# Half of one matmul term moved from TensorE to VectorE in a two-layer gated convolution on eight cores

## Chip, cores and metric

The kernel runs on the 8 cores of one Trainium2 chip. Each core works on its own share of the input and exchanges nothing with the others. The metric is the device time of the slowest core in microseconds (us). PE or TensorE is the matrix engine (PEld its weight loads), DVE or VectorE, ACT or ScalarE and POOL or GpSimd the others, and SP issues the transfers. SBUF is the memory on the chip, PSUM the accumulators of TensorE.

## What is computed

`x` is (4, 1024, 32, 32) in f32. Two layers follow one another, each `x = x + effm(gn(x))`. `gn` normalises over groups of 32 channels. In `effm`, with `gx` the normalised input of one group of 32 channels:

```python
x_h, x_w = mean(gx, axis=3), mean(gx, axis=2)          # rows and columns
x_h, x_w = w_hw @ x_h + b_hw, w_hw @ x_w + b_hw
gate = gx * sigmoid(x_h) * sigmoid(x_w)
x1   = (gate - mu) * rsqrt(var + EPS) * gn_w + gn_b
br1  = prelu(conv3x3(gx, w_b1) + b_b1) + gx
br2  = prelu(conv3x3_dilated(gx, w_b2) + b_b2) + gx
x2   = w_cat @ concat(br1, br2) + b_cat
x11, x21 = softmax(mean(x1)), softmax(mean(x2))        # over the 32 channels
weights  = x11 . x2 + x21 . x1                         # one value per pixel
out  = gx * sigmoid(weights)
```

`gx` stands in `br1` and `br2`, so `weights` has a term in `gx` itself, with one factor per channel. This is the gx term.

## The kernel before

One image is 128 partitions (4 groups of 32 channels) by 1024 pixels in f32, 512 KB. A core has 4 such images and 2 layers, so 8 instances, called images 0 to 7 here; image n+4 is image n in the second layer. Nothing goes back to main memory between the layers.

For one image:

- GpSimd writes the normalised `gx` (L386). ScalarE writes its upper f16 part and GpSimd the rest (L524, L398, tile `hl`). The SP queue copies these 16 times into shifted blocks (`rep`, L299), about 2.2 MB for an image.
- TensorE does both convolutions as 144 matmuls of 32 output columns and 512 pixels (L950), into `zps[0]` and `zps[1]`.
- ScalarE makes the sloped branch of each prelu (L559), VectorE the prelu with its sum over the pixels (L806, `prelu1` and `prelu2`, tiles `pre[0]` and `pre[1]`).
- VectorE adds the two branches (`sum_second`, L860, signals `pre_c`). TensorE makes the logits from the sums (`mean_x2`, L974). VectorE takes them out of PSUM, transposes and reduces them (L834, L837, L839), ScalarE makes the exponents (L571, L572), VectorE the factor u (L844, L847).
- GpSimd and VectorE make the gate (`gate_columns`, L423, and `gate_rows`, L828), ScalarE its squares, GpSimd its factors (L433 to L444).
- VectorE adds u times the gate to the branches (`sum_gate`, L869, tile `wsum`).
- TensorE sums over the channels into `wps`: first the gx term from `hl` (`weights_gx`, L1027, three matmuls for each half of the 1024 pixels: upper part by upper and lower factor, lower part by upper factor), then `wsum` in f32 (`weights`, L1038, two matmuls in the program, four in the trace). `constants` (L1015) adds up a constant.
- ScalarE takes tanh of `wps` (L594), VectorE forms the new x (`update`, L877 in layer 0, L882 in layer 1).

The order on each engine is written out by hand as a prologue, one list of stages for rounds 1 to 6 and an epilogue (`run_steps`, L128). A stage has an offset: `(prelu2, -1)` in round n works on image n-1. On VectorE a round is prelu2, branch_sums, mean, sum_second, logits, row_sums, variance, softmax, sum_gate of image n-1 (the statistics of image n+2), then prelu1 of n, column_sums, gate_rows of n+1 and update of n-1. On TensorE it is the first sixth of image n's convolutions, statistics and `mean_x2` of n-1 between further parts, `weights_gx` of n-1, `fourth`, `constants` and `weights` of n-1, and `fifth` (the last third, which ends the second convolution of n). On GpSimd a round is gate_columns of n+1 (L423, waits for `pre_c` of n-1), deviation (L378, a power of two columns; L380), normalise (L386) and low (L398) of n+2, then the gate's factors. Rounds are counted here from the start of prelu2 on VectorE.

The engines meet through semaphores; `need(eng, name, n)` waits until stage `name` has signalled for image n. `bases` is signalled by the last instruction of `setup_bases` (L727), the one-time setup of the factors. The last image (7) keeps its weights in `zps[0]` and does not form `wsum`.

Of the kernel before, what the change touches and what calls it, by code (L numbers as in the profile page):

```python
# [32 lines left out]
LAST = LAYERS * TILES - 1  # L33
# [16 lines left out]
HALF = NPIX // 2  # L50
# [93 lines left out]
def build(nc, x_in, par_in, hw_in, cat_in, out):  # L144
    with ExitStack() as ctx:
        def sb(name, shape, dt=F32):
            return ctx.enter_context(nc.sbuf_tensor(name, shape, dt))

        def psum(name, shape):
            return ctx.enter_context(nc.psum_tensor(name, shape, F32))  # L150
# [3 lines left out]
        def sem(name):  # L154
            if name not in sems:
                sems[name] = ctx.enter_context(nc.semaphore(name))
            return sems[name]
# [7 lines left out]
                for name in ("scale", "unscale", "bias", "slope_b", "v", "vs", "ratio")}  # L165
        single = {name: sb(name, [P, LAYERS])
                  for name in ("negbmax", "e11", "e11sum", "x11", "k0", "half_b_hw", "gn_w_n", "gn_w_v", "v12",
                               "least_v", "size_v", "small_v", "v_base", "vs_base", "vs_base_r", "whole_v",
                               "per_share", "half_tanh")}

        def col(name, la, k=None):

            return single[name][:, la:la + 1] if k is None else pair[name][:, la, k:k + 1]
# [11 lines left out]
        v_blk = sb("v_blk", [P, LAYERS, P])  # L185
# [14 lines left out]
        gx = [sb(f"gx{i}", [P, NPIX]) for i in range(4)]  # L200
# [5 lines left out]
        pre = [sb(f"pre{k}", [P, NPIX]) for k in range(2)]  # L206
        wsum = sb("wsum", [P, NPIX])
# [13 lines left out]
        def sm(name, n, width=1):  # L221
            if name not in SM:
                SM[name] = (sum(w for _, w in SM.values()), width)
            at, w = SM[name]
            assert at + w <= 48
            return small[:, n.n % 4, at:at + w]
# [5 lines left out]
        wps = psum("wps", [P, NPIX])  # L232
# [7 lines left out]
        def weights_bank(n):  # L240

            return zps[0] if n.n == LAST else wps
# [4 lines left out]
        def need(eng, name, n, per=1):  # L247

            if n.live:
                eng.wait_ge(sem(name), n.done(per))  # L250
# [367 lines left out]
        def _(dve):  # L618
            v = nc.vector
            chain = [0]  # L620

            def then(ins):

                chain[0] += 1
                ins.then_inc(sem("setup_dve"), 1)
                dve.wait_ge(sem("setup_dve"), chain[0])
# [35 lines left out]
            def power_of_two(bound, largest):  # L662


                then(v.tensor_scalar(bound, largest, 2.0 ** -20, None, ALU.max))
                then(v.tensor_scalar(bound.bitcast(I32), bound.bitcast(I32), 0x7F800000, None, ALU.bitwise_and))
# [34 lines left out]
            def setup_bases(n):  # L701

                p2_cat = p2[:, 2 * LAYERS:3 * LAYERS]
                least, size, small_v, base, vs_base, vs_base_r, whole_v, per_share = (
                    single[name][:] for name in ("least_v", "size_v", "small_v", "v_base", "vs_base", "vs_base_r",
                                                 "whole_v", "per_share"))
                dve.wait_ge(sem("v12"), 1)
                power_of_two(p2_cat, wps[:, LARGEST_CAT])  # L710
                v.tensor_scalar(least, p2_cat, 2.0 ** -44, None, ALU.mult)
                v.reciprocal(per_share, p2_cat)
                v.tensor_scalar(single["half_tanh"][:], p2_cat, 2.0 ** -14 / GX, None, ALU.mult)
                then(v.tensor_copy(v_cat, wps[:, SHARES].rearrange("p (l k) -> p l k", k=2)))
                v.tensor_scalar(per_share, per_share, 2.0 ** 13, None, ALU.mult)
                v.scalar_tensor_tensor(size, v_cat[:, :, 0], -1.0, v_cat[:, :, 0], ALU.mult, ALU.max)
                v.tensor_tensor(vs, v_cat, unscale, ALU.mult)
                then(v.tensor_tensor(whole_v, v_cat[:, :, 0], v_cat[:, :, 1], ALU.add))
                v.tensor_tensor(single["v12"][:], whole_v, per_share, ALU.mult)
                then(v.tensor_tensor(small_v, size, least, ALU.is_lt))  # L720
                then(v.scalar_tensor_tensor(small_v, small_v, 2.0, least, ALU.mult, ALU.mult))
                then(v.tensor_tensor(base, v_cat[:, :, 0], small_v, ALU.add))
                then(v.tensor_tensor(vs_base, base, unscale[:, :, 0], ALU.mult))
                then(v.reciprocal(vs_base_r, vs_base))
                v.tensor_tensor(single["gn_w_v"][:], single["gn_w_n"][:], vs_base_r, ALU.mult)
                v.tensor_tensor(ratio[:, :, 1], vs[:, :, 1], vs_base_r, ALU.mult)
                v.scalar_tensor_tensor(base, vs_base, float(GX), per_share, ALU.mult, ALU.mult).then_inc(sem("bases"), 1)  # L727

            def setup_low_blocks(n):

                dve.wait_ge(sem("bases"), 1)
                dve.wait_ge(sem("v12_blk"), 2 * LAYERS)
                v.tensor_tensor(v12_lo[:], v12_blk[:], v12_hi[:], ALU.subtract).then_inc(sem("consts"), 1)
# [121 lines left out]
            def sum_second(n, parts=None):  # L855

                need(dve, "pre1", n)
                for count, at in parts or n.parts:
                    dve.wait_ge(sem("pre2"), count)
                    v.scalar_tensor_tensor(pre[1][:, at], pre[1][:, at], col("ratio", n.layer, 1), pre[0][:, at], ALU.mult,  # L860
                                           ALU.add).then_inc(sem("pre_c"), 1)

            def sum_gate(n):

                need(dve, "u", n)
                need(dve, "pre_c", n)
                need(dve, "gate", n)
                need(dve, "w", n - 1)
                v.scalar_tensor_tensor(wsum[:], gate[n.parity][:], sm("u", n), pre[1][:], ALU.mult,  # L869
                                       ALU.add).then_inc(sem("wsum"), 1)  # L870

            def update(n, parts=None):
# [7 lines left out]
                for count, at in parts or n.parts:  # L880
# [7 lines left out]
                       (variance, 2), (largest_cat, 0), (row_sums, 3), (setup_shares, 0), (column_sums, 1),  # L888
                       (column_sums, 2), (mean, 3), (gate_rows, 0), (prelu1, 0),
                       (setup_bases, 0), (variance, 3), (gate_rows, 1), (prelu2, 0), (setup_low_blocks, 0)],  # L890
                      [(prelu2, -1), (branch_sums, -1), (mean, 2), (sum_second, -1), (logits, -1),
                       (row_sums, 2), (variance, 2), (softmax, -1), (sum_gate, -1), (prelu1, 0),
                       (column_sums, 2), (gate_rows, 1), (update, -1)],
                      [(prelu2, -1), (branch_sums, -1), (sum_second, -1), (logits, -1),
                       (softmax, -1), (sum_gate, -1), (prelu1, 0), (update, -1),
                       (half(prelu2, 0), 0), (branch_sums, 0), (half(prelu2, 1), 0), (half(sum_second, 0), 0),
                       (logits, 0), (half(sum_second, 1), 0), (softmax, 0), (gate_weights, 0),
# [3 lines left out]
        def _(pe):  # L901
            t = nc.tensor
# [114 lines left out]
            def weights_gx(n):  # L1017

                if n.n == 0:
                    pe.wait_ge(sem("consts"), 1)  # L1020
                need(pe, "pre1" if n.n == LAST else "xnew", n if n.n == LAST else n - 1)
                passes = ((0, v12_hi), (0, v12_lo), (1, v12_hi))
                for half in range(2):
                    at = slice(half * HALF, (half + 1) * HALF)
                    for p, (part, w) in enumerate(passes):
                        rows = hl[n.n % HLS][:, part].rearrange("p (h w) -> p h w", w=PITCH)
                        ins = t.matmul(weights_bank(n)[:, at], w[:, n.layer],  # L1027
                                       rows[:, half * HROWS:(half + 1) * HROWS, 0:W], start=(p == 0), stop=False)
                ins.then_inc(sem("wgx"), 1)

            def weights(n):

                if n.n == 0:
                    pe.wait_ge(sem("v_blk"), LAYERS)
                need(pe, "wsum", n)
                for half in range(2):
                    at = slice(half * HALF, (half + 1) * HALF)
                    ins = t.matmul(wps[:, at], v_blk[:, n.layer], wsum[:, at], start=False, stop=True)  # L1038
                ins.then_inc(sem("w"), 1)

            def last_convs(n, parts=None):
# [5 lines left out]
            def last_weights(n, parts=None):  # L1047

                pe.wait_ge(sem("u_blk"), 1)
                for _, at in parts or n.parts:  # L1050
                    t.matmul(weights_bank(n)[:, at], u_blk[:], gate[n.parity][:, at], start=False, stop=True).then_inc(sem("w"), 1)
# [63 lines left out]
```

## Time and profile before

| | |
|---|---|
| median of 2 runs | 146.03 us (145.89 to 146.16) |
| profiled execution | 145.46 us |
| its span on the slowest core (core 5) | 143.4 us |
| spans of the eight cores | 141.9 to 143.4 us |
| PE busy | 124.9 us, 87% of the span |
| DVE busy | 112.4 us, 78% |
| POOL busy | 96.0 us, 67% |
| ACT busy | 81.1 us, 57% |

The span goes from a core's first instruction to its last; the time of an execution has some 2 us around it. A share of busy time is a mean over stages with different limits: the rows further down, by round and by instruction, tell more than it does.

### The profile page before, as it was taken

The numbers are of one execution on the slowest core, as the hardware profiler recorded it, in microseconds if no ns is written. First come the engines' busy times: TensorE is split into PE (matmuls) and PEld (weight loads), VectorE is DVE, ScalarE is ACT, GpSimd is POOL, SyncE is SP. The second block draws the span as 40 slices with busy tenths as digits, with TensorE's granted clock in tenths as the row PEclk, the third lists the DMA queues.
The fourth block names the chain that finished last, engine by engine and source line by source line (L and its number), as shares of the span: only waits on it lengthen the run. The fifth ranks groups of instructions, "written<-read, shape, count | busy, mean of one in ns | idle before, by whom it ended". The sixth has DMA issues, their size and how long they took to land.

```text
span 143.4 us, 3872 instructions; the slowest of 8 cores (141.9 to 143.4 us)
## 1 busy us (share of the span) xinstructions
PE 124.9 (87%) x1442; PEld 66.0 (46%) x1442; DVE 112.4 (78%) x224; ACT 81.1 (57%) x149; POOL 96.0 (67%) x173
## 2 busy tenths in 40 slices
PE   0139999999996989988999999999999999799850
PEld 0129998565443445434544544454444445244420
DVE  0579999779818999998799799999997956736830
ACT  5323359352446659554955875566746635655562
POOL 7750679995899986996999389959986953200000
PEclk9999999999999999999999999999999999999998
DMA  4995998997987076959973968379759960030303
GB/s 139 213 329 180 218 211 186 220 216 175 215 197 169 0 179 151 211 113 218 213 144 82 218 136 180 73 165 216 163 133 212 220 191 6 0 151 0 146 0 146
DMA packets 12130, 22.71 MB, mean 158 GB/s; under 512 B 2256, under 2 KB 4560, under 8 KB 12112
## 3 DMA queue, kind: packets, MB, share of 16 engines
q1 hardware_dynamic: 12112, 22.47, 64.6%
q8 instruction: 11, 0.18, 0.6%
q14 instruction: 7, 0.06, 0.2%
HBM read 2.96 MB, written 2.10 MB: 35 GB/s over the span
## 4 chain that ended last, share of the span: by engine, by line
PE 68%; DVE 10%; issue 6%; ACT 5%; DMA 5%; POOL 3%; SPq 1%; DVEq 0%; POOLq 0%; ACTq 0%
PE zps L950 37%; PE zps L909 9%; PE wps L1038 8%; DMA xin<-x_in 5%; PE wps L1027 5%; ACT slope L559 2%; PE hps L974 2%; DVE pre L860 2%; DVE pre L806 2%; PE hps L989 2%; PE hps L1015 1%; PE sps L1005 1%; DVE xs L751 1%; PE hps L997 1%; DVE xin L882 1%
## 5 line engine op out<-in xcount | busy, mean ns | idle before, releaser
L950 PE MATMUL zps<-rep,whi 128*32 128x512 f16 (+1 forms) x768 | 64.8, 385 | 1.0 <-issue 1.0
L950 PE MATMUL zps<-rep,wlo 128*32 128x512 f16 (+1 forms) x384 | 38.0, 383 | 0.0
L950 PEld LDWEIGHTS zps<-rep,whi 128*32 128x32 f16 (+1 forms) x768 | 20.6, 95 | 28.4 <-issue 9.6
L559 ACT ACTIVATE slope<-zps,slope_b,par 128x1024 f32<-128x1024 f32 (+1 forms) x17 | 19.5, 1147 | 14.2 <-PE zps L950 14.2
L806 DVE SCALAR_TENSOR_TENSOR pre<-zps,bias,slope 128x1024 f32<-128x1024 f32 (+1 forms) x17 | 20.7, 1217 | 5.9 <-ACT slope L559 5.8
L423 POOL TENSOR_TENSOR gate<-gx,colp 128x1024 f32<-128x1024 f32 x8 | 19.8, 2473 | 6.2 <-DVE pre L860 5.9
L828 DVE SCALAR_TENSOR_TENSOR gate<-thw,gate 128x1024 f32<-128x1024 f32 x8 | 14.8, 1854 | 0.8 <-POOL gate L423 0.8
L378 POOL TENSOR_TENSOR small<-small,nums 128x2 f32<-128x2 f32 x8 | 9.6, 1196 | 8.1 <-DVE small L788 8.1
L398 POOL TENSOR_TENSOR hl<-gx,hl 128x1024 f16<-128x1024 f32 x7 | 14.4, 2064 | 0.8 <-ACT hl L524 0.2
L1038 PE MATMUL wps<-wsum,v_blk 128*128 128x512 f32 x28 | 13.7, 613 | 0.0
L950 PEld LDWEIGHTS zps<-rep,wlo 128*32 128x32 f16 (+1 forms) x384 | 10.3, 96 | 7.2
L909 PE MATMUL zps<-ones_all 128*128 128x128 f32 x88 | 13.1, 313 | 0.0
L909 PEld LDWEIGHTS zps<-ones_all 128*128 128x128 f32 x88 | 12.3, 225 | 0.0
L550 ACT ACTIVATE junk<-gate,small 128x1024 bf16<-128x1024 f32 x8 | 9.1, 1143 | 5.3 <-POOL small L428 5.3
L594 ACT ACTIVATE wps<-wps,small,half_tanh 128x1024 f32<-128x1024 f32 x7 | 8.2, 1177 | 6.7 <-PE wps L1038 6.7
L860 DVE SCALAR_TENSOR_TENSOR pre<-pre,ratio 128x1024 f32<-128x1024 f32 (+1 forms) x9 | 10.5, 1162 | 0.0
L989 PE MATMUL hps<-small,mean_blk 128*128 128x1 f32 x16 | 3.4, 280 | 8.0 <-DVE small L747 7.5
L869 DVE SCALAR_TENSOR_TENSOR wsum<-gate,small,pre 128x1024 f32<-128x1024 f32 x7 | 9.9, 1420 | 0.2
L524 ACT ACTIVATE hl<-xin,small 128x1024 f16<-128x1024 f32 x4 | 5.0, 1239 | 8.7 <-POOL small L380 8.7
L433 POOL TENSOR_TENSOR small<-small,nums 128x1 f32<-128x1 f32 x8 | 7.4, 924 | 3.6 <-ACT junk L550 3.5
L1027 PE MATMUL wps<-hl,v_hi 128*128 128x512 f16 x28 | 9.5, 379 | 0.0
L543 ACT ACTIVATE thw<-sps,half_b_hw,small 128x64 f32<-128x64 f32 x8 | 3.2, 403 | 8.6 <-PE sps L1005 7.1
(155 smaller groups left out, 216.4 us busy)
## 6 DMA issues: line engine op xcount, KB each, us to landing
rep<-hl SPq DMA_DIRECT2D x64, 136.0 KB, 2.9
rep<-hl SPq DMA_DIRECT2D x32, 131.8 KB, 2.6
rep<-hl SPq DMA_DIRECT2D x32, 127.5 KB, 3.1
xin<-x_in SPq DMA_DIRECT2D x3, 512.0 KB, 8.5
out<-xin SPq DMA_DIRECT2D x3, 512.0 KB, 3.3
xin<-x_in SPq DMA_DIRECT2D x2, 256.0 KB, 3.5
w_cat<-cat_in SPq DMA_DIRECT2D x1, 512.0 KB, 9.5
out<-xin SPq DMA_DIRECT2D x2, 256.0 KB, 2.1
```

The lines of the kernel that those rows point to most:

```text
L378: g.tensor_tensor(sm("rs", n, 2), sm("veps", n, 2), nums[:, 0:2], ALU.pow).then_inc(sem("rs"), 1)
L398: g.tensor_tensor(dst[:, 1, :, 0:W], img(gx[n.n % 4][:]), dst[:, 0, :, 0:W], ALU.subtract).then_inc(sem("l"), 1)
L423: g.tensor_tensor(img(gate1[n.parity][:]), img(gx[n.n % 4][:]), cols, ALU.mult).then_inc(sem("gate1"), 1)
L559: a.activation(slope[k][:, at], zps[k][:, at], ACT.Identity, bias=col("slope_b", la, k), scale=vec[f"a_b{k + 1}"][la]).then_inc(sem(f"slop ...
L806: v.scalar_tensor_tensor(pre[k][:, at], zps[k][:, at], col("bias", n.layer, k), slope[k][:, at], ALU.add, ALU.max, accum_out=sums[:, i:i + ...
L828: v.scalar_tensor_tensor(img(gate[n.parity][:]), rows, 1.0, img(gate1[n.parity][:]), ALU.add, ALU.mult, accum_out=sm("gsum", n)).then_inc( ...
L860: v.scalar_tensor_tensor(pre[1][:, at], pre[1][:, at], col("ratio", n.layer, 1), pre[0][:, at], ALU.mult, ALU.add).then_inc(sem("pre_c"), 1)
L869: v.scalar_tensor_tensor(wsum[:], gate[n.parity][:], sm("u", n), pre[1][:], ALU.mult, ALU.add).then_inc(sem("wsum"), 1)
L909: t.matmul(bank[:, HALF:HALF + P], ones_all[:], ones_all[:], start=True, stop=True)
L950: ins = t.matmul(zps[k][g * CG:(g + 1) * CG, half * HALF:(half + 1) * HALF], w[0:used, la, k, d, :], rows, start=(d == 0 and p == 0), stop ...
L1027: ins = t.matmul(weights_bank(n)[:, at], w[:, n.layer], rows[:, half * HROWS:(half + 1) * HROWS, 0:W], start=(p == 0), stop=False)
L1038: ins = t.matmul(wps[:, at], v_blk[:, n.layer], wsum[:, at], start=False, stop=True)
```

## The change

`sum_gx`, a new stage on VectorE, multiplies the first 512 pixels of `gx` by a factor per channel and adds them to `pre[1]`, after sum_second and before logits, for images 0 to 6. The factor is v12 divided by v_base, since TensorE multiplies everything in `wsum` by v_base later. Setup makes that factor with two instructions on two columns, after a wait for `bases`. `weights_gx` does only the second half of the pixels for these images, and the first matmul of `weights` now starts the accumulation of the first half. The last image is done as before.

```diff
+                dve.wait_ge(sem("bases"), 1)
+                then(v.reciprocal(single["v12_base"][:], base))
+                then(v.tensor_tensor(single["v12_base"][:], single["v12_base"][:], single["v12"][:], ALU.mult))
...
+            def sum_gx(n):
+
+                need(dve, "pre_c", n)
+                need(dve, "gx", n)
+                at = slice(0, HALF)
+                v.scalar_tensor_tensor(pre[1][:, at], gx[n.n % 4][:, at], col("v12_base", n.layer), pre[1][:, at], ALU.mult,
+                                       ALU.add).then_inc(sem("pre_gx"), 1)
...
             def sum_gate(n):
...
+                need(dve, "pre_gx", n)
                 v.scalar_tensor_tensor(wsum[:], gate[n.parity][:], sm("u", n), pre[1][:], ALU.mult,
                                        ALU.add).then_inc(sem("wsum"), 1)
...
-                      [(prelu2, -1), (branch_sums, -1), (mean, 2), (sum_second, -1), (logits, -1),
+                      [(prelu2, -1), (branch_sums, -1), (mean, 2), (sum_second, -1), (sum_gx, -1), (logits, -1),
...
-                      [(prelu2, -1), (branch_sums, -1), (sum_second, -1), (logits, -1),
+                      [(prelu2, -1), (branch_sums, -1), (sum_second, -1), (sum_gx, -1), (logits, -1),
...
-                for half in range(2):
+                for half in range(0 if n.n == LAST else 1, 2):
                     at = slice(half * HALF, (half + 1) * HALF)
...
-                    ins = t.matmul(wps[:, at], v_blk[:, n.layer], wsum[:, at], start=False, stop=True)
+                    ins = t.matmul(wps[:, at], v_blk[:, n.layer], wsum[:, at], start=(half == 0), stop=True)
```

## Rows read from the trace of the kernel before

**Rows 1.** Windows: length, busy us (instructions) PE, PEld, DVE, ACT, POOL; clock; DMA.

```profile
51.77:65.34 13.57, 12.46 (x150) 5.76 (x154) 12.90 (x23) 8.88 (x16) 11.51 (x19) 1.00 0.75 171
...
93.10:106.52 13.42, 13.42 (x167) 6.28 (x168) 12.92 (x19) 8.87 (x16) 11.44 (x19) 1.00 0.73 166
```

**Rows 2.** Chain that ended last, core 5: start us, us, what.

```profile
63.92 0.97 issue
...
84.10 1.32 PE wps L1027 x6
...
87.14 1.82 PE wps L1038 x4
...
113.42 1.82 PE wps L1038 x4
...
125.26 0.38 PE hps L1015 x2
```

**Rows 3.** Timeline, VectorE, round 4: start us, us, line, shapes, [idle before].

```profile
79.78 1.28 DVE L806 SCALAR_TENSOR_TENSOR pre<-zps,bias,slope 128x1024 f32<-128x1024 f32 x1 [1.26 <-ACT slope L559]
...
81.45 1.28 DVE L860 SCALAR_TENSOR_TENSOR pre<-pre,ratio 128x1024 f32<-128x1024 f32 x1
...
84.98 1.38 DVE L869 SCALAR_TENSOR_TENSOR wsum<-gate,small,pre 128x1024 f32<-128x1024 f32 x1
...
89.38 2.39 DVE L828 SCALAR_TENSOR_TENSOR gate<-thw,gate 128x1024 f32<-128x1024 f32 x1
...
91.71 1.27 DVE L877 SCALAR_TENSOR_TENSOR xmid<-wps,small,gx 128x1024 f32<-128x1024 f32 x1
...
93.10 1.28 DVE L806 SCALAR_TENSOR_TENSOR pre<-zps,bias,slope 128x1024 f32<-128x1024 f32 x1
```

**Rows 4.** Timeline, VectorE, setup and the first sum_second.

```profile
33.94 0.16 DVE L723 TENSOR_TENSOR vs_base<-v_base,unscale 128x2 f32<-128x2 f32 x1
34.14 0.17 DVE L724 RECIPROCAL vs_base_r<-vs_base 128x2 f32<-128x2 f32 x1
...
36.05 1.28 DVE L806 SCALAR_TENSOR_TENSOR pre<-zps,bias,slope 128x1024 f32<-128x1024 f32 x1 [0.20 <-ACT slope L559]
...
37.69 1.27 DVE L860 SCALAR_TENSOR_TENSOR pre<-pre,ratio 128x1024 f32<-128x1024 f32 x1
```

**Rows 5.** Timeline, VectorE, L860 on half an image and the next instruction.

```profile
133.13 0.75 DVE L860 SCALAR_TENSOR_TENSOR pre<-pre,ratio 128x512 f32<-128x512 f32 x1
133.80 0.25 DVE L834 TENSOR_SCALAR lrep<-hps,par 128x32 f32<-128x32 f32 x1
```

**Rows 6.** Timeline, VectorE, L869 in rounds 3 and 6.

```profile
71.41 1.28 DVE L869 SCALAR_TENSOR_TENSOR wsum<-gate,small,pre 128x1024 f32<-128x1024 f32 x1
...
111.19 1.82 DVE L869 SCALAR_TENSOR_TENSOR wsum<-gate,small,pre 128x1024 f32<-128x1024 f32 x1
```

**Rows 7.** Timeline, GpSimd, rounds 3 and 4.

```profile
71.07 0.70 POOL L378 TENSOR_TENSOR small<-small,nums 128x2 f32<-128x2 f32 x1 [0.24 <-DVE small L788]
71.85 0.89 POOL L380 TENSOR_TENSOR small<-small 128x1 f32<-128x1 f32 x1
...
74.16 2.07 POOL L398 TENSOR_TENSOR hl<-gx,hl 128x1024 f16<-128x1024 f32 x1
...
82.91 2.36 POOL L423 TENSOR_TENSOR gate<-gx,colp 128x1024 f32<-128x1024 f32 x1 [1.87 <-DVE pre L860]
85.23 1.70 POOL L378 TENSOR_TENSOR small<-small,nums 128x2 f32<-128x2 f32 x1
...
88.63 2.06 POOL L398 TENSOR_TENSOR hl<-gx,hl 128x1024 f16<-128x1024 f32 x1
```

**Rows 8.** Timeline, core 4, VectorE and GpSimd around 106.8 us.

```profile
106.83 1.31 DVE L860 SCALAR_TENSOR_TENSOR pre<-pre,ratio 128x1024 f32<-128x1024 f32 x1
106.85 0.22 POOL L416 TENSOR_SCALAR colp<-thw 128x32 f32<-128x32 f32 x1
```

**Rows 9.** Timeline, GpSimd, round 1.

```profile
38.19 0.82 POOL L440 TENSOR_TENSOR small<-small,gn_w_v 128x1 f32<-128x1 f32 x1
```

More of the change, by code:

```diff
@@ L168, in build @@
                                "least_v", "size_v", "small_v", "v_base", "vs_base", "vs_base_r", "whole_v",
-                               "per_share", "half_tanh")}
+                               "per_share", "half_tanh", "v12_base")}
         def col(name, la, k=None):
```

## The prediction

> **What bounds the kernel now.** I read the windows by round first, then the chain of waits, then VectorE's and GpSimd's timelines of one round side by side; the page's share of busy time (PE 87%, DVE 78%) hides what those show. All times are of core 5, the slowest, whose profiled execution took 145.46 us with a span of 143.4 us; that is 0.57 us under the median of the runs, 146.03 us, so a change of the span is added to the median.
>
> In a full round (from prelu2 of image n-1 to prelu2 of image n; round 5 begins at 93.10) TensorE is busy 13.42 of 13.42 us and VectorE 12.92 [rows 1]. The chain runs along TensorE through such a round, with `weights_gx` in it as six matmuls in 1.32 us [rows 2]; that suggests that 0.66 us per round can be had by dropping three. But VectorE has hardly half a microsecond to take over what TensorE gives up, and one more view is needed: what follows what across the engines.
>
> Read round 4 in that way [rows 3]. prelu2 (L806) starts at 79.78, `sum_second` (L860) ends at 82.73, 2.95 later. `sum_gate` (L869) starts 2.25 after that; between the two stand the logits, two reductions, the exponents and u. It ends at 86.36. TensorE's L1038, which needs it, starts at 87.14 because TensorE was still busy, not because of wsum [rows 2]. From L1038 the way is fixed: 1.82 of L1038, then `fifth`, then ScalarE's slope2, then the next prelu2 at 93.10, 5.96 after L1038 began. So there is a loop through three engines: 2.95 + 2.25 + 1.38 (L869) + 0.05 (hand-over, an estimate from the 0.04 in [rows 4]) + 5.96 = 12.59 us. It was not the bound, TensorE's 13.3 us was; but it is only 0.73 us shorter.
>
> **What the change removes.** Three of six matmuls of L1027 in seven of eight images: 0.66 us of TensorE each, 4.6 us in all [rows 2]. The last image keeps six. Where TensorE waits already, before and behind the four full rounds, this gives nothing: in the end stretch L1015 starts at 125.26 behind a chain of VectorE and ScalarE instructions [rows 2]. `start` moves to the first half's L1038, which adds no instruction.
>
> **What it adds in a round.** One 128x512 scalar_tensor_tensor between L860 and the logits. The nearest row is L860 in its halves: 0.75 us, and the instruction behind it starts 0.67 after it began [rows 5]. Here the new one first waits for L860's own semaphore, so it starts at L860's end plus 0.04 (so much lies between the end of L723 and the start of L724, which waits for it, [rows 4]). So everything behind L860 moves by 0.04 + 0.75 = 0.79 us. Bounds: 0.67 if the wait were free, and 2.3 more if the new instruction is held (third rival below). What is queued behind it on VectorE is the logits, and with them the exponents on ScalarE, wsum, and TensorE's L1038. The added wait of `sum_gate` for it costs nothing: it ended 2.25 us earlier.
>
> The loop therefore becomes 2.95 + 0.79 + 2.25 + 1.28 + 0.05 + 5.96 = 13.28 us (L869 at 1.28, see next). TensorE's own work falls to 13.3 - 0.66 = 12.7 and stops being the bound. The gain on TensorE is thus worth some 0.04 us in a round (13.32 to 13.28), not 0.66.
>
> **Who holds whom.** VectorE and GpSimd get in each other's way, and that decides whether VectorE itself needs more than 13.28. L869 takes 1.28 when alone [rows 6], but 1.38 in round 4, where GpSimd's L423 runs until 85.27, and L828 takes 2.39 behind L398 [rows 3, 7]. The other way round, L378 takes 1.70 behind L869 instead of 0.70, and ends 0.70 after 86.23, a moment 0.13 before L869's end [rows 3, 7]. So of these pairs (VectorE with two inputs in SBUF, GpSimd with any) the one that comes second stands still until the first is nearly through. Without the wait for slope2 VectorE was ready for the next prelu2 at 92.98, the end of L877: 13.20 us a round. The new instruction adds 0.79; it also holds L423, which starts only 0.18 after L860's end (82.91 against 82.73) and so after the new one. L423 is released 0.13 before the new instruction's end, runs 2.36 and has its successor L378 start 0.04 before its own end: 2.19 us after the end of the new one. L869 comes 2.25 after it and no longer meets L423: 0.10 back. That makes 13.20 + 0.79 - 0.10 = 13.89 us if L378 still comes behind L869.
>
> By the numbers it comes 0.06 us ahead of it. Round 3 shows that order: L378 at 71.07, L869 at 71.41, both at their short times, and L380 held instead [rows 6, 7]. L398 then ends at 76.23, 3.54 after the end of L869 (72.69); in round 4 it is 4.33 (86.36 to 90.69). As L828 is held until L398 is nearly through, 0.79 us of the round go: 13.10, which fits under the loop's 13.28. On core 4 GpSimd's L416 came even 0.02 behind L860 and passed unheld, L860 losing 0.03 [rows 8]. I take L378 first, 13.28 us a round and 0.03 a round for the brush, and keep 13.89 as the upper end.
>
> The Trainium skill says on its page "SBUF — State Buffer", section "Who interferes with whom", that the port pair shared by VectorE and GpSimd is locked exclusively for the whole instruction, by whoever issues first. By that L378 would hold L869 for its full 0.70 and the round would be 13.78 us; [rows 6, 7] differ, since L869 ran through unheld beside it.
>
> **The first round.** Setup gets a wait and two tiny instructions. In the row of such steps each takes 0.20 from start to start [rows 4], so 0.4 to 0.53 us before `variance` and `gate_rows`; prelu2 of image 0 had 0.20 to spare waiting for slope2, so L860 (37.69) comes some 0.40 later [rows 4]. GpSimd's L440, already held by L860 (0.82 for one column of 128, ending just behind it, [rows 9]), is held 0.40 longer, and its followers then meet the new instruction. If one of them slips through ahead of it and the next is held, 0.85; if all are held, 1.10; if none, 0.40. This GpSimd work leads to the sums of the gate, the exponents and L869 of image 0, with TensorE waiting, so it is on the path. I take 0.85.
>
> **The sum.** Start of round 2 (51.77): +0.85. Four rounds of 13.28 and 0.03: 53.24. In round 3 TensorE's `first` waits 0.97 on core 5 [rows 2], for copies whose transfer starts behind an L398 of round 1; if that moves by 0.85 too, L869 of round 3 moves from 71.41 to 72.26 [rows 6], where the loop alone would have it at 51.77 + 0.85 + 13.31 + 2.95 + 0.79 + 2.25 = 71.92: 0.34 more. 53.58 against 54.75 before (51.77 to 106.52, where rounds 2 to 5 begin and end, [rows 1]): -1.17. Round 6 has no GpSimd L378 or L398; its L869 was held 0.54 (1.82, [rows 6]). L423 there is pushed back by the new instruction, L869 ends 0.48 later, and TensorE had about 0.36 of room before L1038 at 113.42 [rows 2]: +0.12. Behind it, image 6's logits, exponents, c and L1015 are the path and move by the whole +0.79. Together 0.85 - 1.17 + 0.12 + 0.79 = +0.59: a span of 144.0, and 146.03 + 0.59 = 146.6 us, no change that can be told: a measurement of this kernel tells about 2% (2.9 us).
>
> **Rivals.** (1) VectorE bound: L869 wins the tie against L378, in each round alike since the distances repeat. Four rounds of 13.89 are 55.56, with the 0.34 hidden: +0.81 instead of -1.17, so +2.57, 148.6 us, slower. It decides at 0.06 us. For it: L869 waiting first did win in round 4; against: the order of starts worked out above. Chance 0.28. (2) L378 holds L869 for its full length: it is nearly through 0.57 after its start (0.70 - 0.13), which is 0.06 before L869's, so 0.50 a round; four times that less the hidden 0.34 and 4 x 0.03 gives 148.1 us; against it is round 3. Chance 0.05. (3) Slower beyond doubt: L423 reaches the port before the new instruction, in the gap that its wait leaves behind L860. The new one then waits until L423 is through, 2.3 us in each of four rounds on the loop: 146.6 + 9.2 = 155.8 us. It decides at the 0.04 against 0.18 behind L860's end; the margin of 0.14 is large beside the steps seen. Chance 0.06. (4) TensorE stays the bound: the added 0.79 finds cover, four rounds gain 0.66 each, and the two ends cost nothing: 146.03 - 2.64 = 143.4 us. For it speaks TensorE at 13.3 of 13.3 in every round; against it the loop, which has 0.73 of room. Chance 0.09. That leaves 0.52 for the forecast.
>
> **Numbers.** The forecast's own range is 145.8 to 146.9 (the first round from 0.40 to 1.10, the copies' wait moving or not). 145.4 to 149.0 takes in rival 1 and part of 4. Faster by over 2% (under 143.1): 0.03, a third of rival 4. Slower by over 2% (over 148.95): rival 3 and a good third of rival 1, 0.17. Within: 0.80.
>
> **What would show it.** The new instruction 0.75 us long, 0.04 behind L860; L1027 in half its time; TensorE idle 0.5 to 0.6 us in each full round, just ahead of L1038, and L1038 starting right behind L869. Rounds of 13.3 us, L378 at 0.70 ahead of L869. Rival 1 shows as L378 at 1.70, L828 at 2.4, rounds of 13.9 and prelu2 not waiting for slope2. Rival 3 shows as the new instruction at 3 us. TensorE without idle time and rounds of 12.7 would make the whole reading wrong, and so would round 2 starting at the old 51.8.

## The result, and the profile after

| | before | after |
|---|---|---|
| median in the runs that compare the two | 145.46 us | 149.36 us |
| profiled execution | 145.46 us | 149.68 us |
| span of the slowest core | 143.4 us (core 5) | 147.9 us (core 1) |

The ratio is 1.0274, with a 95% interval of 1.0245 to 1.0303: slower. The forecast was 146.6 us and no change that can be told; its range ended at 149.0 us. Some executions of any kernel here run some per cent longer on one die or both: the medians take in all executions, the ratios leave those out.

Behind the change the line numbers shift: prelu1 and prelu2 are L809, sum_second L863, the new sum_gx L871, sum_gate L881, gate_rows L831, the convolutions L962, `constants` L1027, `weights_gx` L1039, `weights` L1050. Lines of ScalarE and GpSimd keep their numbers.

The rounds come first. The chain that ended last on core 1 (start us, us, what) shows the start of prelu2 in each:

```profile
43.76 2.63 issue
46.39 0.35 PE hps L1027 x2
46.74 3.00 PE wps L1050 x4
...
54.34 1.30 DVE pre L809 x2
...
81.20 1.30 DVE pre L809 x2
...
87.18 1.29 DVE wsum L881
88.48 0.04 issue
88.52 1.98 PE wps L1050 x4
90.50 2.73 PE zps L962 x48
...
93.32 1.22 ACT slope L559
...
94.64 1.30 DVE pre L809 x2
...
108.06 1.30 DVE pre L809 x2
...
121.15 1.30 DVE pre L809 x2
...
127.83 0.38 PE hps L1027 x2
128.21 2.55 PE wps L1050 x4
```

In a full round the chain no longer runs along TensorE as in [rows 2]: it goes prelu2, sum_second, sum_gx, logits, wsum, `weights`, the last convolution parts, slope2, prelu2. From 81.20 to 94.64 that is 13.44 us. Set beside the starts of core 5 before [rows 1, 3] (51.77, 106.52, 119.37, end 143.4), the 4.5 us of span come in four pieces:

| stretch | predicted | measured (core 1 after against core 5 before) |
|---|---|---|
| up to the start of round 2 | +0.85 | 54.34 - 51.77 = +2.57 |
| rounds 2 to 5 | -1.17 | 53.72 - 54.75 = -1.03 |
| round 6 | +0.12 | 13.09 - 12.85 = +0.24 |
| end | +0.79 | 26.75 - 24.03 = +2.72 |

The four full rounds, on which most of the prediction's working went, came within 0.14 us of the forecast, but partly by luck: the loop took 0.12 us more in each than worked out, and 0.34 us set down for a wait for copies did not come. The gain there is that wait on core 5, not a shorter loop: core 1, whose round 3 had no such wait, took 53.64 us for rounds 2 to 5 before and 53.72 after. Of the two ends 3.65 us are too much. 0.46 of this is scatter between cores (the first prelu1 starts at 31.28 on core 1 after and at 30.82 on core 5 before); 1.26 in the first round and 1.93 at the end are left, where the prediction had costed TensorE's side at nothing. There `weights` (L1050) took 3.00 and 2.55 us in the chain instead of 1.98. TensorE's granted clock says why. Windows of core 1 after (columns as in [rows 1]):

```profile
44.00:46.00 2.00, 0.00 (x0) 0.00 (x0) 1.36 (x3) 1.91 (x7) 2.00 (x2) 1.00 0.89 211
46.00:48.00 2.00, 1.61 (x5) 0.89 (x6) 2.00 (x4) 0.96 (x2) 1.92 (x4) 0.81 0.24 53
48.00:50.00 2.00, 2.00 (x7) 0.31 (x9) 2.00 (x2) 0.78 (x3) 1.90 (x2) 0.50 0.00 0
50.00:52.00 2.00, 2.00 (x36) 0.93 (x32) 2.00 (x3) 1.28 (x2) 1.92 (x3) 0.83 0.00 1
126.00:128.00 2.00, 0.17 (x2) 0.17 (x2) 1.88 (x4) 1.91 (x5) 0.00 (x0) 1.00 0.00 0
128.00:130.00 2.00, 2.00 (x6) 0.73 (x6) 1.05 (x2) 0.87 (x2) 0.00 (x0) 0.79 0.19 74
130.00:132.00 2.00, 2.00 (x17) 0.51 (x20) 0.00 (x0) 1.14 (x1) 0.00 (x0) 0.50 0.49 197
132.00:134.00 2.00, 2.00 (x40) 0.87 (x35) 1.28 (x1) 0.19 (x2) 0.00 (x0) 0.85 0.00 0
```

TensorE stands idle ahead of `constants` (44 to 46, 126 to 128), then gets half its clock (0.50, which is 1.2 of 2.4 GHz) for the work behind. In the kernel before, core 1 keeps 1.00 in the same stretch:

```profile
48.00:50.00 2.00, 2.00 (x44) 1.02 (x40) 2.00 (x1) 0.72 (x3) 2.00 (x2) 1.00 0.00 0
```

What stood ahead of it is in TensorE's timeline, here core 1 after (in brackets the idle time before the instruction):

```profile
46.39 0.35 PE L1027 MATMUL hps<-small,half_blk 128*128 128x1 f32 x2 [2.63 <-issue]
...
127.83 0.38 PE L1027 MATMUL hps<-small,half_blk 128*128 128x1 f32 x2 [2.05 <-ACT small L581]
```

In the kernel before, here core 5, the same two places had 1.20 and 0.79 us:

```profile
45.15 0.35 PE L1015 MATMUL hps<-small,half_blk 128*128 128x1 f32 x2 [1.20 <-issue]
...
125.26 0.38 PE L1015 MATMUL hps<-small,half_blk 128*128 128x1 f32 x2 [0.79 <-ACT small L581]
```

The added work on VectorE makes `constants` later, and the three matmuls that were removed had stood shortly ahead of it (in round 1 with `fourth` between, at the end directly), so what was taken from TensorE was added to its wait.

Not every core loses the clock at both places. Round 1 (prelu2 of image 0 to that of image 1) takes 16.07 us on core 4, 17.4 on cores 0, 1, 3 and 7, 18.9 on cores 2, 5 and 6; from the end of round 6 to the end of the span it is 24.7 to 25.0 us on cores 2, 5 and 6 and 26.5 to 26.8 on the others. Core 4 in round 1, timeline and windows:

```profile
45.86 0.35 PE L1027 MATMUL hps<-small,half_blk 128*128 128x1 f32 x2 [2.60 <-issue]
```

```profile
46.00:48.00 2.00, 2.00 (x10) 0.76 (x14) 2.00 (x3) 1.21 (x2) 1.92 (x4) 1.00 0.72 165
48.00:50.00 2.00, 2.00 (x41) 1.02 (x44) 2.00 (x2) 1.53 (x4) 1.90 (x2) 1.00 0.00 0
```

It waited 2.60 us and kept its clock. The mean clock of the cores (span, mean granted clock) fits: 0.988 to 0.997 on all cores before, and after

```profile
core 1: 147.9 us, clock 0.971
core 2: 146.1 us, clock 0.969
core 4: 145.9 us, clock 0.983
```

In a full round VectorE and GpSimd stand as the prediction had them. Timelines of round 4 on core 1, first VectorE, then GpSimd:

```profile
82.87 1.28 DVE L863 SCALAR_TENSOR_TENSOR pre<-pre,ratio 128x1024 f32<-128x1024 f32 x1
84.19 0.75 DVE L871 SCALAR_TENSOR_TENSOR pre<-gx,v_base,pre 128x512 f32<-128x512 f32 x1
...
87.18 1.28 DVE L881 SCALAR_TENSOR_TENSOR wsum<-gate,small,pre 128x1024 f32<-128x1024 f32 x1
...
91.49 1.60 DVE L831 SCALAR_TENSOR_TENSOR gate<-thw,gate 128x1024 f32<-128x1024 f32 x1
...
94.64 1.28 DVE L809 SCALAR_TENSOR_TENSOR pre<-zps,bias,slope 128x1024 f32<-128x1024 f32 x1 [0.33 <-ACT slope L559]
```

```profile
84.33 2.85 POOL L423 TENSOR_TENSOR gate<-gx,colp 128x1024 f32<-128x1024 f32 x1 [1.57 <-DVE pre L863]
87.14 0.72 POOL L378 TENSOR_TENSOR small<-small,nums 128x2 f32<-128x2 f32 x1
...
89.93 2.08 POOL L398 TENSOR_TENSOR hl<-gx,hl 128x1024 f16<-128x1024 f32 x1
```

L423 comes behind the new instruction and is held by it; L378 begins 0.04 ahead of L881, which runs at 1.28; L831 takes 1.60 where it took 2.39 in [rows 3].

### The profile page after: what moved, and what is told of

Same layout as the page of the kernel before. It is cut to its first block, busy times and chain, and to the rows that moved or that the text cites. A ratio compares the mean times of both kernels' runs of the same rounds, so it can differ in the third digit from the quotient of the medians.

```text
span 147.9 us, 3848 instructions; the slowest of 8 cores (145.9 to 147.9 us)
## 1 busy us (share of the span) xinstructions
PE 124.7 (84%) x1421; PEld 64.8 (44%) x1421; DVE 115.2 (78%) x233; ACT 81.4 (55%) x149; POOL 96.8 (65%) x173
## 4 chain that ended last, share of the span: by engine, by line
PE 49%; DVE 27%; ACT 9%; issue 6%; DMA 5%; SPq 1%; DVEq 0%; ACTq 0%
PE zps L962 24%; PE wps L1050 10%; PE zps L921 8%; ACT slope L559 7%; DVE pre L863 6%; DVE pre L809 5%; DMA xin<-x_in 5%; DVE wsum L881 4%; DVE pre L871 3%; DVE xs L746 3%; DVE lall L840 1%; DVE xin L894 1%; PE hps L1027 1%; DVE lrep L837 1%; DVE small L842 1%
## 5 line engine op out<-in xcount | busy, mean ns | idle before, releaser
L962 PE MATMUL zps<-rep,whi 128*32 128x512 f16 (+1 forms) x768 | 65.7, 390 | 0.4 <-issue 0.4
L962 PE MATMUL zps<-rep,wlo 128*32 128x512 f16 (+1 forms) x384 | 38.5, 390 | 0.0
L962 PEld LDWEIGHTS zps<-rep,whi 128*32 128x32 f16 (+1 forms) x768 | 20.7, 97 | 30.1 <-issue 11.7
L423 POOL TENSOR_TENSOR gate<-gx,colp 128x1024 f32<-128x1024 f32 x8 | 22.1, 2768 | 8.4 <-DVE pre L863 8.2
L809 DVE SCALAR_TENSOR_TENSOR pre<-zps,bias,slope 128x1024 f32<-128x1024 f32 (+1 forms) x17 | 20.7, 1217 | 7.4 <-ACT slope L559 7.4
L1050 PE MATMUL wps<-wsum,v_blk 128*128 128x512 f32 x28 | 15.7, 689 | 0.5
L398 POOL TENSOR_TENSOR hl<-gx,hl 128x1024 f16<-128x1024 f32 x7 | 14.5, 2067 | 0.7 <-ACT hl L524 0.2
L962 PEld LDWEIGHTS zps<-rep,wlo 128*32 128x32 f16 (+1 forms) x384 | 10.3, 97 | 7.5 <-issue 0.3
L921 PE MATMUL zps<-ones_all 128*128 128x128 f32 x88 | 13.2, 314 | 0.0
L831 DVE SCALAR_TENSOR_TENSOR gate<-thw,gate 128x1024 f32<-128x1024 f32 x8 | 12.6, 1570 | 0.7 <-POOL gate L423 0.7
L378 POOL TENSOR_TENSOR small<-small,nums 128x2 f32<-128x2 f32 x8 | 6.6, 828 | 8.2 <-DVE small L791 8.2
L863 DVE SCALAR_TENSOR_TENSOR pre<-pre,ratio 128x1024 f32<-128x1024 f32 (+1 forms) x9 | 10.5, 1163 | 0.0
L1001 PE MATMUL hps<-small,mean_blk 128*128 128x1 f32 x16 | 3.4, 280 | 7.8 <-DVE small L750 7.8
L881 DVE SCALAR_TENSOR_TENSOR wsum<-gate,small,pre 128x1024 f32<-128x1024 f32 x7 | 9.3, 1333 | 0.2
L1027 PE MATMUL hps<-small,half_blk 128*128 128x1 f32 x16 | 2.9, 252 | 6.8 <-ACT small L581 4.1
L754 DVE TENSOR_REDUCE xs<-xmid 128x32 f32<-128x1024 f32 x4 | 7.9, 1985 | 0.0
```

What stands on the lines that cost most here:

```text
L398: g.tensor_tensor(dst[:, 1, :, 0:W], img(gx[n.n % 4][:]), dst[:, 0, :, 0:W], ALU.subtract).then_inc(sem("l"), 1)
L423: g.tensor_tensor(img(gate1[n.parity][:]), img(gx[n.n % 4][:]), cols, ALU.mult).then_inc(sem("gate1"), 1)
L809: v.scalar_tensor_tensor(pre[k][:, at], zps[k][:, at], col("bias", n.layer, k), slope[k][:, at], ALU.add, ALU.max, accum_out=sums[:, i:i + ...
L831: v.scalar_tensor_tensor(img(gate[n.parity][:]), rows, 1.0, img(gate1[n.parity][:]), ALU.add, ALU.mult, accum_out=sm("gsum", n)).then_inc( ...
L921: t.matmul(bank[:, HALF:HALF + P], ones_all[:], ones_all[:], start=True, stop=True)
L962: ins = t.matmul(zps[k][g * CG:(g + 1) * CG, half * HALF:(half + 1) * HALF], w[0:used, la, k, d, :], rows, start=(d == 0 and p == 0), stop ...
```

## The experiments

Theory A: the round is the loop through VectorE and TensorE, as predicted, and the rest of the loss is TensorE's clock behind its longer waits. Rivals: the waits themselves, GpSimd's conflicts, or the copies of the images cost it, whatever TensorE does meanwhile.

**Work in the two waits.** The changed kernel with small matmuls, whose results are not read, where TensorE stands:

```diff
+            def fill(n):
+                if n.n == 0:
+                    for _ in range(7):
+                        t.matmul(zps[1][:, HALF:HALF + P], ones_all[:], ones_all[:], start=True, stop=True)
+                if n.n == LAST - 1:
+                    need(pe, "pre2", n)
+                    for _ in range(5):
...
-  (weights_gx, -1), (fourth, 0), (constants, -1)
+  (weights_gx, -1), (fourth, 0), (fill, -1), (constants, -1)
```

> The changed kernel, with 7 small matmuls put into TensorE's wait of round 1 (some 2.6 us) and 5 into that of the end stretch (some 2.1 us), into a half bank that nothing reads before it is overwritten. Theory A (TensorE's clock falls to half after these longer waits): the granted clock stays at 1.00 behind both, round 1 takes 16.1 us on all cores instead of 16.1 to 18.9, the stretch from the last full prelu2 of round 7 to the end 24.8 instead of 24.8 to 26.8; 146.5 to 147.0 us in all against 149.4. Theory B (the waits themselves are the cost, the clock only shows them): 149.4, unchanged.

Measured: 147.02 us, ratio 1.0046 (1.0021 to 1.0071). Round 1 is 16.06 to 16.10 us on all eight cores, the end 24.8 to 25.3, the full rounds 13.43 as without the filling. Timeline and windows of its core 1:

```profile
43.06 1.83 PE L928 MATMUL zps<-ones_all 128*128 128x128 f32 x14
45.85 0.35 PE L1037 MATMUL hps<-small,half_blk 128*128 128x1 f32 x2 [0.96 <-issue]
```

```profile
48.00:50.00 2.00, 2.00 (x41) 1.02 (x44) 2.00 (x2) 1.54 (x4) 1.90 (x2) 1.00 0.00 1
```

On core 1 `constants` starts 9.44 us after prelu2 in round 1 and 6.68 at the end, with the filling and without; only what TensorE did ahead of it differs. Work that computes nothing, put into a wait, takes 1.0274 down to 1.0046. So some 2.3 of the 2.7 per cent were the clock; the rest, some 0.7 us, is near the 0.6 us that had been forecast.

**TensorE keeps all six matmuls.** VectorE adds its term as well, so the gx term is there twice for the first 512 pixels:

```diff
-                for half in range(0 if n.n == LAST else 1, 2):
+                for half in range(2):
...
-                    ... start=(half == 0), stop=True)
+                    ... start=False, stop=True)
```

> The changed kernel, with TensorE doing all six matmuls of the gx term again (so that term counts twice in the first half of the pixels): the added work alone. Theory A (the loop prelu2 - sum_second - sum_gx - logits - wsum - weights - fifth - slope2 sets the round, at 13.43 us): rounds 2 to 5 at 13.43 as in the changed kernel, since TensorE needs 13.35; the waits in round 1 and at the end 0.66 shorter, so less or no clock is lost; 146.5 to 149.4 us. Theory C (TensorE sets the round and the three matmuls were a gain of 0.66 each): rounds of 14.0, 152 us or more.

Measured: 148.25 us, 1.0104 (1.0061 to 1.0148). Rounds of 13.43 us again (the second 13.57 on the cores that kept their clock), so the three matmuls have no part in the round. The end is 24.8 to 25.3 on all cores. Round 1 is 16.1 on four cores, whose waits were 1.31 to 1.90 us, and 17.4 on cores 1, 4, 5 and 7, whose waits were 1.91 to 2.03 us, as on core 1:

```profile
45.73 0.37 PE L1027 MATMUL hps<-small,half_blk 128*128 128x1 f32 x2 [2.03 <-issue]
```

With the removal undone, the kernel is faster than the change in full: removing three matmuls had cost 1.7 per cent (1.0274 against 1.0104), by making two waits longer.

**The removal alone.** The kernel before, three matmuls fewer, and nothing added on VectorE, so the first 512 pixels have no gx term:

```diff
-                for half in range(2):
+                for half in range(0 if n.n == LAST else 1, 2):
```

> The kernel before, with TensorE's three matmuls taken out and nothing put on VectorE (the first half of the pixels has no gx term): the saving alone. Theory A (VectorE needs 13.2 us a round of its own, L378 being held behind wsum): rounds 2 to 5 at 13.1 to 13.2 us, 0.2 less each than before, and TensorE's wait in round 1 0.66 longer, with or without a loss of clock: 144.3 to 146.5 us against 145.5. Theory C (TensorE alone sets the round): rounds of 12.7, 142 us.

Measured: 146.37 us, 1.0005 (0.9969 to 1.0040). The full rounds fall from some 13.4 to 13.1 us, VectorE's own length, as the loop theory has it. But round 1 is 17.1 on cores 4 and 6 instead of 15.73, its wait having grown from 1.20 to 1.9, and TensorE stands up to 1.89 us in round 3 on cores 1, 2 and 7, and up to 1.37 us ahead of the last image's convolutions on cores 2, 4, 5 and 7. These waits come ahead of matmuls that read `rep`; the profile names no releaser for them, so that they are waits for copies, here and below, is argued and not shown. Taking matmuls from the busiest engine bought nothing.

**The first image left to TensorE.** `sum_gx` begins with image 1, and the setup of its factor goes behind wsum of image 0:

```diff
+ON_PE = (0, LAST)
...
-                       (softmax, -1), (sum_gate, -1), (prelu1, 0),
+                       (softmax, -1), (sum_gate, -1), (setup_gx, -1), (prelu1, 0),
```

> The changed kernel, with image 0 as before the change (six matmuls, no sum_gx) and the two setup instructions moved behind wsum of image 0. Theory A (setup and the first sum_gx hold up GpSimd's work on the gate of image 0 by 0.8 us, and the longer wait of TensorE behind it costs the clock): round 1 at 15.75 us with the clock at 1.00, the rest as in the changed kernel with its loss at the end: 146.5 to 147.5 us. If round 1 lost time for another reason: 149.4.

Measured: 148.44 us, 1.0122 (1.0057 to 1.0188), more than expected. Round 1 is as before, 15.75 us on all cores, and that loss is gone. The end still took 26.5 to 26.6 on cores 0, 3 and 6, and round 3 was 14.3 on cores 3 and 5, which waited there ahead of matmuls on `rep`: core 3 had both, and the slowest core sets the time.

**The loop broken.** `fifth` is split; half of it goes ahead of `constants` and `weights`, so that less lies between wsum and the next prelu2:

```diff
-  (weights_gx, -1), (fourth, 0), (constants, -1), (weights, -1),
-  (fifth, 0)],
+  (weights_gx, -1), (fourth, 0), (fifth, 0), (constants, -1), (weights, -1),
+  (sixth, 0)],
```

> The changed kernel, with the first half of the last third of the convolutions moved ahead of constants and weights on TensorE, so that 1.4 us less work stands between wsum and slope2. Theory A (the loop through wsum, weights, fifth and slope2 sets the round at 13.43 us, VectorE alone would need 13.1): rounds 2 to 5 at 13.1 to 13.2 us; round 1 at 16.1 us without a loss of clock, as TensorE has work in its wait there; the loss at the end stays: 145.5 to 147.0 us. Theory B (VectorE's added work sets the round by itself): 13.43 as before.

Measured: 147.42 us, 1.0127 (1.0075 to 1.0180). Two things at once. The full rounds fell to 13.00 us, as the loop theory said. But round 2 took 16.0 on cores 1, 3, 5, 6 and 7, which had not been expected. Core 3 there, timeline and windows of TensorE:

```profile
53.52 0.38 PE L1001 MATMUL hps<-small,mean_blk 128*128 128x1 f32 x2 [1.82 <-DVE xmid L889]
```

```profile
52.00:54.00 2.00, 0.48 (x4) 0.48 (x4) 2.00 (x5) 0.00 (x0) 1.64 (x6) 1.00 0.74 163
54.00:56.00 2.00, 2.00 (x26) 0.71 (x25) 1.87 (x5) 1.34 (x2) 1.13 (x7) 0.65 0.94 216
56.00:58.00 2.00, 2.00 (x20) 1.23 (x16) 1.57 (x5) 1.44 (x4) 1.49 (x1) 0.50 0.64 144
58.00:60.00 2.00, 2.00 (x20) 0.48 (x12) 1.29 (x2) 0.60 (x3) 1.34 (x1) 0.50 0.97 224
```

With less of its work behind `weights`, TensorE reached the statistics of image 4 early and waited 1.82 us for the update; the clock fell again, in a new place. Core 2 waited 1.83 us there, kept 1.00 and had its round in 13.00.

**The split with five small matmuls at the end** (the second half of the first experiment's `fill`).

> As e5_split, with 5 small matmuls in TensorE's wait of the end stretch. Theory A: in addition the end stretch at 24.8 us with the clock at 1.00 on all cores: 145.0 to 145.8 us.

Measured: 147.44 us in the profiled execution, 145.0 to 145.8 having been expected; no ratio is given for it. The end was 24.8 to 25.8, without the 26.4 of two cores; round 2 still 16.0 on cores 2, 5 and 7 and 14.4 on 3 and 6. That left the second round as the seat of the loss.

**The split, with images 0 and 6 left to TensorE**, by `ON_PE = (0, LAST - 1, LAST)`.

> As e5_split, with the images 0 and 6 as before the change (so that neither the first round nor the end has a sum_gx) and the setup of its factor behind wsum of image 0; no small matmuls. Theory A: round 1 15.75, rounds 2 to 5 at 13.1 to 13.2, the end stretch 24.0 us, the clock at 1.00: 0.8 us less than the kernel before, 0.5%, if the copies' wait of round 3 stays as it is.

Measured: 146.09 us, 1.0012 (0.9977 to 1.0046). Round 1 (15.7 us) and rounds 3 to 6 (13.0 to 13.2, round 6 12.1 to 12.5) as expected, but round 2 again 16.0 on cores 2, 3 and 4 and 14.4 on 6 and 7, and the end took 24.3 to 26.2 us instead of 24.0: TensorE stood up to 2.10 us ahead of the last image's convolutions. So the 0.5 per cent expected did not come.

**The split in the kernel before**, without the change.

> The kernel before, with the same move of half a third of the convolutions ahead of constants and weights. Theory A (before the change TensorE's 13.35 us set the round, not the loop): no change, within 0.3%. If the loop had been the bound already: 0.2 to 0.3 us less a round.

Measured: 148.18 us, 1.0141 (1.0076 to 1.0205): a miss. Round 2 was 16.70 on core 6 and 15.12 on core 7, behind waits of 1.78 and 1.74 us for the update, with the clock at 0.50 and 0.54 in the windows behind them. So the split brings that wait by itself.

**Work in the new wait.** Three kernels, each with eight small matmuls ahead of the statistics of image 4: the changed kernel with the split (and five at the end), the kernel before with the split, and the split with images 0 and 6 left to TensorE.

```diff
+            def fill(n):
+                if n.n == 2:
+                    for _ in range(8):
+                        t.matmul(sps[:, 256:256 + P], ones_all[:], ones_all[:], start=True, stop=True)
...
-                      [(first, 0), (mean_x, 2), (hw_gates, 1),
+                      [(first, 0), (fill, 0), (mean_x, 2), (hw_gates, 1),
```

> The changed kernel with its last four convolution parts split (as in the run before with the split), plus eight small matmuls into unread columns of a PSUM bank ahead of the MEAN matmul of image 4, where TensorE of the split kernel stood 1.8 us, and five in the wait at the end. Clock theory: the second round's 16.0 us of the split were TensorE at half its clock behind that 1.8 us wait; with the wait cut to about 0.8 the second round takes 13.0 on all cores, the end 24.8 to 25.3, and the sum from round 1 is 16.08 + 4 x 13.0 + 12.15 + 25.0 = 105.2 against 106.2 of before: 0.990 to 0.998 of before, about 144.5 to 145.7 us. Rival: the second round is long because the split moves TensorE against the copies of the images, and what TensorE does in its wait is all the same: second round 16.0 on several cores again, 1.01 of before.

> The kernel before with the same split, plus the eight small matmuls ahead of the MEAN matmul of image 4. Clock theory: the split alone was slower than before (1.014) by the same loss of clock in the second round; with the small matmuls all cores have a second round of 13.3 to 13.5 and the time is that of before, 0.995 to 1.005. Rival (the split costs by the copies or by its own order): 1.01 to 1.02 again, with second rounds of 15 to 17 us on some cores.

> The split kernel with images 0 and 6 left to TensorE whole (six matmuls), plus the eight small matmuls ahead of the MEAN matmul of image 4. Clock theory: 15.74 + 4 x 13.0 + 12.2 + 24.3 to 26 (the copies of the last image can hold the end by 1.3) = 104.3 to 106 against 106.2 of before: 0.985 to 0.998 of before, 143.8 to 145.6 us, and no second round over 13.3. Rival: second rounds of 14.4 to 16.0 on several cores as without the small matmuls, 1.00 of before.

| kernel | without these matmuls | with them (first row: and with the five at the end) |
|---|---|---|
| change, split | 1.0127 (1.0075 to 1.0180) | 0.9954 (0.9919 to 0.9988) |
| before, split | 1.0141 (1.0076 to 1.0205) | 0.9998 (0.9965 to 1.0031) |
| change for images 1 to 5, split | 1.0012 (0.9977 to 1.0046) | 0.9855 (0.9814 to 0.9896), 143.78 us |

No round 2 is above 13.02 us in the first and third kernel, nor above 13.70 in the second (13.3 to 13.5 had been expected). The last kernel, core 3, TensorE's timeline and windows there:

```profile
49.85 2.05 PE L937 MATMUL sps<-ones_all 128*128 128x128 f32 x16
51.74 0.38 PE L1016 MATMUL hps<-small,mean_blk 128*128 128x1 f32 x2
```

```profile
52.00:54.00 2.00, 2.00 (x30) 0.99 (x29) 1.87 (x5) 1.12 (x2) 1.25 (x8) 1.00 0.92 210
54.00:56.00 2.00, 2.00 (x30) 1.07 (x30) 1.90 (x6) 1.66 (x4) 1.28 (x1) 1.00 0.96 224
```

The rival, that the copies or the order of the split made round 2 long, falls three times over. And the last kernel beats both: against the second, which has the same split and filling but not the change, the add on VectorE is worth 1.4 per cent where it stands beside other work.

## Why the prediction was wrong

The step that failed is this one of "What the change removes": "Where TensorE waits already, before and behind the four full rounds, this gives nothing." It took less TensorE work there as free. The wait ahead of `constants` grew by 1.43 us in round 1 (1.20 to 2.63) and by 1.26 at the end (0.79 to 2.05): some 0.8 us at each because its inputs came later (in round 1 by the setup and the new instruction together), and the rest because matmuls that had filled part of the time were gone (L1039 takes 0.76 us in the chain, [rows 2] had 1.32). TensorE then ran at half its clock, for 1.3 or 2.8 us more in round 1 and 1.6 to 2.0 at the end. The kernel with work in the waits shows it, and no rival of the prediction named it: rival 1 had nearly the right time, 148.6 us, but none of its signs (L378 at 1.70, L831 at 2.4, rounds of 13.9) is there.

The Trainium skill, "TensorE: Matmul & The Clock Gate", section "Why this matters for your kernels", asks that no idle gaps above a certain length be left in TensorE between bursts of matmuls, since they bring its clock down to the lower level. The waits here are shorter than the page's limit, and the clock fell all the same on core 1 (2.63 us, then 0.50), though not on core 4 (2.60 us, then 1.00); the measurement decides.

The other steps:

- **sum_gx**: 0.75 us at 0.04 behind sum_second, as predicted. So the way from prelu2 to `weights` is 7.32 us (81.20 to 88.52), which is the prediction's 2.95 + 0.79 + 2.25 + 1.28 + 0.05.
- **The other leg of the loop** was mis-sized: 6.12 us instead of 5.96, since `weights` takes 1.98 us in the chain when TensorE comes to it out of a wait and 1.82 when it comes out of other matmuls [rows 2]. Rounds of 13.43 instead of 13.31.
- **TensorE no longer the bound**: right. It waits 0.34 us ahead of `constants` in round 4 (0.5 to 0.6 was forecast), and with all six matmuls kept the rounds are the same.
- **L378 ahead of L881 by a hair**: right, 0.04 us in round 4 instead of 0.06; L398 ends 3.55 us after wsum (88.46 to 92.01), where 3.54 was taken from round 3. By the rule that the prediction took from the Trainium skill, "SBUF — State Buffer", section "Who interferes with whom", that whoever issues first gets the shared port pair for the whole instruction, L881 would have been held until L378's end at 87.86, 0.68 us, and would have shown as 1.96 us. It took 1.28. (For that rule the prediction wrote rounds of 13.78 us; with its own margin of 0.06 a full hold is 0.64, so 13.92.)
- **The first round** from the first prelu1 to the start of round 2, on the core that kept its clock: 21.71 us (core 4, 30.77 to 52.48) against 20.95 (core 5 before, 30.82 to 51.77), +0.76; +0.85 was forecast.
- **The end**, on cores that kept their clock: 24.8 against 24.0 us, the forecast 0.79.
- **The wait for copies in round 3**: gone after the change, where 0.34 us of delay had been left in the sum. It shows on some cores in some kernels (3 and 5 before; 1, 2 and 7 with the removal alone) and not in others, and what sets that was not settled.

## What to carry to other kernels

Work taken off an engine beside one of its waits makes the wait longer, and for TensorE a longer wait can cost more than the work did: before cutting matmuls, list the places where it will stand, and read the granted clock behind each. A loop through two engines decides what an added instruction costs; once its return leg was split, the add left out for the images beside TensorE's waits, and the wait that the split brought filled with matmuls, the same add gained 1.4 per cent. A slower kernel is not proof that the idea is bad: fill the waits first and measure again.

## What the runs showed of the hardware

- The length of a wait alone did not tell whether the clock fell. At 1.63 us (core 3 of the split with images 0 and 6 left to TensorE) and at 1.74 and 1.78 us (cores 7 and 6 of the kernel before with the split) it fell, at 1.83 and 2.60 us it held (core 2 of the changed kernel with the split, core 4 of the changed kernel). Cores of one program differ: with all six matmuls kept, core 5 lost it behind 1.91 us in round 1 and core 3 kept it behind 1.90. What sets it stays open.
- The loss came in steps: round 1 took 16.07, 17.4 or 18.9 us, round 2 of the three kernels with the change and the split, without matmuls in that wait, 13.0, 14.4 or 16.0, to within 0.1 us.
- Matmuls whose results are not read, in a wait that was there anyway, cost nothing measurable. The kernel before with the split and with them took 0.9998 of the time of the kernel before, and on core 3 of the last kernel what stood behind them (L1016) began 0.13 us after prelu2, as in the split without them (L1001).
